# Criss-cross attention: nine slots of x and seven of turned pixels, dummy matmuls at the start, and another order of work between columns and rows

**Profiler page.** One profiled execution on the slowest core, in us unless ns is written; L12 is line 12 of the kernel. 1 busy time (PEld: TensorE's weight loads), 2 busy tenths in 40 slices (PEclk: granted clock), 3 DMA queues, 4 the chain that ended last, 5 costly groups with the idle time before them and its releaser, 6 DMA issues.

```text
span 468.4 us, 12652 instructions; the slowest of 8 cores (457.6 to 468.4 us)
## 1 busy us (share of the span) xinstructions
PE 448.0 (96%) x4912; PEld 422.5 (90%) x4912; DVE 355.6 (76%) x823; ACT 236.1 (50%) x701; POOL 186.7 (40%) x193
## 2 busy tenths in 40 slices
PE   4798999999999998999999999999999999999997
PEld 3586998888888897899999999999999999999996
DVE  3548999888899877677777777777777777777742
ACT  3536777777777767344444444444444444444210
POOL 1534666656666303333333333333333333333330
PEclk9859999999999998999999999999999999999999
DMA  7984799999998983676666666666666666667646
GB/s 183 261 218 128 201 259 258 249 251 252 257 244 237 256 215 99 199 202 198 187 201 189 197 198 194 202 185 211 195 193 193 194 194 194 199 203 203 203 136 202
DMA packets 62683, 96.51 MB, mean 206 GB/s; under 512 B 6304, under 2 KB 43680, under 8 KB 62624
## 3 DMA queue, kind: packets, MB, share of 16 engines
q1 hardware_dynamic: 62624, 95.71, 73.9%
HBM read 76.81 MB, written 18.87 MB: 204 GB/s over the span
## 4 chain that ended last, share of the span: by engine, by line
PE 77%; DMA 13%; issue 3%; SPq 2%; DVE 2%; POOL 1%; ACT 1%; POOLq 0%; DVEq 0%; ACTq 0%
PE v_ps L413 40%; PE y_ps L396 18%; PE score_bank L372 5%; PE v_ps L396 4%; DMA x_turned_more<-x_pix 4%; DMA x_turned<-x_pix 3%; DMA y<-x_grp 2%; PE v_ps L344 2%; PE y_ps L344 2%; PE v_ps L372 2%; DMA y<-x_cols 2%; PE y_ps L350 1%; PE v_ps L350 1%; DMA qk_line<-x_cols 1%; POOL x_lo L753 1%
## 5 line engine op out<-in xcount | busy, mean ns | idle before, releaser
L761 POOL TENSOR_TENSOR y_lo<-y,y_hi 128x384 fp32r<-128x384 f32 x96 | 97.5, 1016 | 202.4 <-ACT y_hi L536 200.4
L413 PE MATMUL v_ps<-y_hi,wv_hi 128*128 128x384 f32 x384 | 131.7, 343 | 0.8 <-DVE y L680 0.8
L413 PE MATMUL v_ps<-y_lo,wv_hi 128*128 128x384 f32 x384 | 129.1, 336 | 0.0
L413 PE MATMUL v_ps<-y_hi,wv_lo 128*128 128x384 f32 x384 | 129.0, 336 | 0.0
L536 ACT CAST y_hi<-y 128x384 fp32r<-128x384 f32 x96 | 49.3, 514 | 102.1 <-PE v_ps L413 85.6
L648 DVE STREAM_TRANSPOSE probs_turned_even<-probs 32x128 f32<-32x128 f32 x297 | 89.4, 301 | 6.0
L673 DVE TENSOR_TENSOR y<-y_ps,y 128x384 f32<-128x384 f32 x96 | 76.5, 868 | 8.4 <-PE y_ps L396 8.4
L396 PE MATMUL y_ps<-probs_turned_even,x_turned 96*64 96x96 f32 x1776 | 82.1, 250 | 0.7 <-DVE probs_turned_even L648 0.7
L396 PEld LDWEIGHTS y_ps<-probs_turned_even,x_turned 96*64 96x64 f32 x1776 | 75.6, 138 | 5.1 <-issue 2.0
L522 ACT ACTIVATE score_bank<-score_bank,small 96x96 f32<-96x96 f32 x144 | 43.2, 300 | 69.6 <-DVE small L624 69.6
L413 PEld LDWEIGHTS v_ps<-y_hi,wv_hi 128*128 128x128 f32 x384 | 72.5, 189 | 4.0 <-DVE y L680 1.2
(11 more groups left out here) (77 smaller groups left out, 573.0 us busy)
## 6 DMA issues: line engine op xcount, KB each, us to landing
x_turned<-x_pix SPq DMA_DIRECT2D x156, 192.0 KB, 5.1
y<-x_grp SPq DMA_DIRECT2D x24, 768.0 KB, 6.2
out<-y SPq DMA_DIRECT2D x46, 384.0 KB, 2.6
arrivals<-x_cols SPq DMA_DIRECT2D x45, 192.0 KB, 6.6
x_turned_more<-x_pix SPq DMA_DIRECT2D x30, 192.0 KB, 6.5
qk<-x_cols SPq DMA_DIRECT2D x30, 192.0 KB, 6.8
y<-x_cols SPq DMA_DIRECT2D x12, 192.0 KB, 8.8
qk_line<-x_cols SPq DMA_DIRECT2D x9, 192.0 KB, 7.3
```

The lines of the kernel that those rows point to most:

```text
L413: mm = pe.matmul(v_ps[m][:, 0:UP], w[:, k, m * P:(m + 1) * P], ys[:, k, :], start=(k == 0 and n == 0), stop=(k == KT - 1 and n == TERMS - 1))
L761: pool.tensor_tensor(y_lo[:, k, :], y[:, k, group(g)], y_hi[:, k, :].bitcast(F32), ALU.subtract)\
```

**Old kernel.**

| | before |
|---|---|
| median of 3 runs (lowest to highest) | 472.02 us (471.75 to 478.44) |
| the profiled execution's own time | 470.12 us |
| span of its slowest core, core 1 | 468.4 us |
| spans of cores 0 to 7 | 461.2, 468.4, 467.2, 461.8, 457.6, 465.6, 466.5, 463.8 us |
| mean granted clock of cores 0 to 7 | 0.995, 0.981, 0.996, 0.996, 1.000, 0.992, 0.991, 0.996 |
| TensorE busy on core 1 | 448.0 us (96% of the span) |
| VectorE, ScalarE, GpSimd busy | 76%, 50%, 40% |
| DMA, core 1 | 96.51 MB, mean 206 GB/s |
| TensorE waiting for ScalarE's high part of x | 8.7 us in 7 waits, longest 5.3 us |
| TensorE waiting for turned pixels | 2.0 us in 5 waits |
| first `values` of row group 1 waiting for VectorE's output of group 0 | 0.8 us |

**Computes.**

```python
q = einsum('bchw,oc->bohw', x, wq) + bq        # 64 channels
k = einsum('bchw,oc->bohw', x, wk) + bk        # 64 channels
v = einsum('bchw,oc->bohw', x, wv) + bv        # 512 channels
att_h = softmax(einsum('bchw,bcgw->bwhg', q, k), axis=-1)   # along each column
out_h = einsum('bchw,bwhg->bchw', v, att_h)
att_w = softmax(einsum('bchw,bchg->bhwg', q, k), axis=-1)   # along each row
out_w = einsum('bchg,bhwg->bchw', v, att_w)
return gamma * (out_h + out_w) + x             # x is (8, 512, 96, 96) f32
```

**Modification.** Slots: `arrivals` holds x chunks from its column C on, in four slots, so with `qk_line` and the four unused ends of `qk` there are nine. The first 512 columns of `arrivals` become a seventh slot of turned pixels (`TURNED`), and two more, not three, are added for the last columns. The x loads run one chunk less ahead of `mix`.

Start: the three small loads are issued by ScalarE. GpSimd zeroes a tile first, and TensorE multiplies zeros into a bank that is written over later, before and between the projections of units 0 and 2.

Turn from columns to rows: the `scores` of unit 25 come behind the `mix` of unit 24. The values of k = 0 (its two high terms for all m, then the low one) and k = 1 of row group 0 come next, with the `turn` of unit 25 inside them, then the `scores` of unit 26 and the `mix` of unit 25. VectorE and ScalarE take their parts in a matching order. `load_rest(0)` is issued ahead of the turned pixels of unit 26, not behind them.

```diff
-    TURNED = 6
+    MORE = 6
+    TURNED = 7
     AHEAD = 6
-    LAST = 3
+    LAST = 2
...
-    SLOTS = 6
+    SLOTS = 5
...
+        zeros = y[:, KT - 1, (EARLY + 1) * UP:(EARLY + 2) * UP]
...
-        x_slots = ([arrivals[:, s * UP:(s + 1) * UP] for s in range(SLOTS - 1)] + [qk_line[:, :]]
+        x_slots = ([arrivals[:, C + s * UP:C + (s + 1) * UP] for s in range(SLOTS - 1)] + [qk_line[:, :]]
...
-            if slot >= TURNED:
-                return x_turned_last[:, slot - TURNED, :]
+            if slot >= MORE:
+                return x_turned_last[:, slot - MORE, :]
...
# SyncE
-            sp.dma_start(bqk_col, bqk).then_inc(small_in, 16)
-            sp.dma_start(bv_col, bv).then_inc(small_in, 16)
-            sp.dma_start(gamma_col, gamma.to_broadcast([P, 1])).then_inc(small_in, 16)
             load_early_x(1, KT - 1)
...
             for t in range(EARLY + 1, AHEAD):
                 for k in range(KT):
-                    load_x(t, k)
-            for t in range((LAST_FROM - TURNED) // LINES):
+                    if t * KT + k < AHEAD * KT - 1:
+                        load_x(t, k)
+            for t in range(COLS - 5):
                 for j in range(LINES):
                     load_turned(t * LINES + j + TURNED)
-                    if t + AHEAD < COLS - 2:
-                        load_x(t + AHEAD, j)
-                    elif COLS - 2 <= t + AHEAD - 1 < COLS:
+                    n = (t + AHEAD) * KT + j - 1
+                    if n < (COLS - 2) * KT:
+                        load_x(n // KT, n % KT)
+                    elif COLS - 2 <= t + AHEAD - 1:
                         load_x(t + AHEAD - 1, j)
...
+            load_rest(0)
             for g in range(ROWS):
                 if COLS + g + 2 < UNITS:
                     for j in range(LINES):
                         load_turned((COLS + g + 2) * LINES + j)
-                if g == 0:
-                    load_rest(0)
...
# TensorE
+            def spin_on_zeros(columns):
+
+                pe.matmul(y_ps[0][0:L, 0:columns], zeros[:, 0:L], zeros[:, 0:columns], start=True, stop=True)
...
-            project(0)
+            pe.wait_ge(pad_zeroed, 1)
+            for _ in range(3):
+                spin_on_zeros(UP)
+            project(0, [0])
+            spin_on_zeros(UP)
+            project(0, range(1, KT))
             project(1, range(0, 2))
             scores(0)
             project(1, range(2, KT))
-            project(2)
+            for k in range(KT - 1):
+                spin_on_zeros(UP // 2)
+                project(2, [k])
+            project(2, [KT - 1])
+            spin_on_zeros(UP // 2)
...
-            scores(COLS + 1)
             for j in range(LINES):
                 mix(COLS, j)
-            turn(COLS + 1)
-            for g in range(ROWS - 1):
+            scores(COLS + 1)
+            for m in range(KT):
+                values(0, 0, m, range(TERMS - 1))
+            for m in range(KT):
+                values(0, 0, m, range(TERMS - 1, TERMS))
+            for m in range(KT):
+                values(0, 1, m)
+                if m == 1:
+                    turn(COLS + 1)
+            scores(COLS + 2)
+            for j in range(LINES):
+                mix(COLS + 1, j)
+            for k in range(2, KT):
+                for m in range(KT):
+                    values(0, k, m)
+            for g in range(1, ROWS - 1):
...
# ScalarE
+            act.dma_start(bqk_col, bqk).then_inc(small_in, 16)
+            act.dma_start(bv_col, bv).then_inc(small_in, 16)
+            act.dma_start(gamma_col, gamma.to_broadcast([P, 1])).then_inc(small_in, 16)
...
             take_column(W - 1)
+            split_wv(2)
+            split_wv(3)
+            split_y(0, 0)
             exps(COLS + 1)
-            split_y(0, 0)
+            split_y(0, 1)
             stage_q(2)
             stage_k(2)
-            split_wv(2)
-            split_y(0, 1)
-            split_wv(3)
...
# VectorE
             take_column(W - 2)
-            row_max(COLS + 1)
             for j in range(LINES):
                 add_row(W + j)
+            row_max(COLS + 1)
+            split_wv(2)
             divide(COLS + 1)
             turn(COLS + 1)
-            split_wv(2)
             split_wv(3)
...
# GpSimd
+            pool.memset(zeros, 0.0).then_inc(pad_zeroed, 1)
+            pool.wait_ge(pad_zeroed, 1)
```

More of the change, by code:

```diff
@@ L71, in build @@
             x_lo = sb("x_lo", [P, KT, UP], F32R, columns_only)
-            x_turned_more = sb("x_turned_more", [P, TURNED - KEPT, C], F32, columns_only)
+            x_turned_more = sb("x_turned_more", [P, MORE - KEPT, C], F32, columns_only)
             probs_turned_odd = sb("probs_turned_odd", [P, LINES, L], F32, columns_only)
@@ L121, in build @@
             t = chunk_at(n)[0]
-            free = ([3, 4, 5, 9] if t == COLS - 1 else [0, 1, 2, 8] if t == COLS - 2 else
+            free = ([2, 3, 4, 8] if t == COLS - 1 else [0, 1, 2, 7] if t == COLS - 2 else
                     [s for s in range(len(x_slots)) if s < SLOTS or t <= COLS - TAIL + s - SLOTS])
@@ L301, in _ @@
                 for k in range(KT):
-                    load_x(t, k)
-            for t in range((LAST_FROM - TURNED) // LINES):
+                    if t * KT + k < AHEAD * KT - 1:
+                        load_x(t, k)
+            for t in range(COLS - 5):
                 for j in range(LINES):
                     load_turned(t * LINES + j + TURNED)
-                    if t + AHEAD < COLS - 2:
-                        load_x(t + AHEAD, j)
-                    elif COLS - 2 <= t + AHEAD - 1 < COLS:
+                    n = (t + AHEAD) * KT + j - 1
+                    if n < (COLS - 2) * KT:
+                        load_x(n // KT, n % KT)
+                    elif COLS - 2 <= t + AHEAD - 1:
                         load_x(t + AHEAD - 1, j)
-            for line in range(LAST_FROM, (COLS + 2) * LINES):
+            for line in range((COLS - 5) * LINES + TURNED, (COLS + 2) * LINES):
                 load_turned(line)
@@ L361, in scores @@
                 if u == 0:
-                    pe.wait_ge(pad_zeroed, 1)
+                    pe.wait_ge(pad_zeroed, 2)
                 if unit_before(u) is not None:
@@ L387, in mix @@
                 if u == 1 and j == 0:
-                    pe.wait_ge(pad_zeroed, 3)
+                    pe.wait_ge(pad_zeroed, 5)
                 if j == 0:
@@ L399, in mix, with values @@
                 mm.then_inc(mix_done, 1)
-            def values(g, k, m):
+            def values(g, k, m, terms=range(TERMS)):
                 if g == 0 and m == 0:
@@ L407, in values @@
                     pe.wait_ge(out_done, (g - 1) * KT + m + 1)
-                for n, (w, ys) in enumerate([(wv_hi, y_hi), (wv_lo, y_hi), (wv_hi, y_lo)]):
+                for n in terms:
+                    w, ys = [(wv_hi, y_hi), (wv_lo, y_hi), (wv_hi, y_lo)][n]
                     if m == 0 and n == 0:
@@ L416, in values, with spin_on_qk @@
                     mm.then_inc(v_done, 1)
-                elif m == KT - 1:
+                elif m == KT - 1 and TERMS - 1 in terms:
                     mm.then_inc(y_used, 1)
-            project(0)
+            def spin_on_zeros(columns):
+                pe.matmul(y_ps[0][0:L, 0:columns], zeros[:, 0:L], zeros[:, 0:columns], start=True, stop=True)
+            def spin_on_qk():
+                pe.matmul(v_ps[0][0:L, 0:UP // 2], qk[:, 0:L], qk[:, 0:UP // 2], start=True, stop=True)
+            pe.wait_ge(pad_zeroed, 1)
[4 more added lines that the diff above has]
+            project(0, range(1, KT))
             project(1, range(0, 2))
@@ L766, in _ @@
             pool.memset(x_turned_more[0:P - L, :, :], 0.0).then_inc(pad_zeroed, 1)
-            pool.wait_ge(pad_zeroed, 3)
+            pool.memset(x_turned_last[0:P - L, 0, :], 0.0).then_inc(pad_zeroed, 1)
+            pool.wait_ge(pad_zeroed, 5)
             for t in range(FIRST, COLS):
```

**Forecast.** The prediction took TensorE to bound the rows and TensorE with DMA the columns, the slowest of eight cores setting the metric. Its terms, 1 + 1.5 + 0.5 + 1.7 + 0.8 = 5.5 us off 472.0, gave 466.5 us, range 461 to 471.

**After the run.** Faster: a run takes 0.59% less time than it did.

| | before | after |
|---|---|---|
| median (lowest to highest) | 473.3 us (469.64 to 521.23), 20 runs | 469.62 us (467.95 to 481.3), 20 runs |
| ratio to before, 95% interval | | 0.9941 (0.9919 to 0.9964) |
| span of the slowest core in the profiled execution | 468.4 us | 471.4 us |
| mean granted clock, cores 0 to 7 | 0.995, 0.981, 0.996, 0.996, 1.000, 0.992, 0.991, 0.996 | 0.996, 0.989, 0.996, 0.989, 0.996, 0.996, 0.989, 0.996 |
| TensorE waiting for VectorE's output of group 0, slowest core | 0.8 us | 1.2 us |

By the ratio the change saves 0.6%, about 2.8 us. It is clear of the measurement's uncertainty and about half of what was forecast.

The account below looks back on a forecast made before the run.

Parts of the forecast that it names:

- the seventh slot of turned pixels: In the columns: one x slot traded for it gives each such load about 1.5 us more lead, saving 1.5 us.
- the turn to the rows: Between columns and rows: values ready once unit 24's sums are in save 1 us of idle and 0.7 us of clock.
- the wait for the rest of row group 0: At row group 0: the 0.8 us wait should go, as its load is put ahead.
- 1 us for the clock: At 20 to 36 us on core 1: dummy matmuls keep the 2.4 GHz level, worth about 1 us to the metric.
- 0.5 us for the small loads: In SyncE's queue: three small loads leave it, saving about 0.5 us.
- nine x slots starve the projections: In the columns: later x chunks hold back turned pixels, losing 0.3 us in each of some 15 units; 475 us.

**Why the prediction was too large.**

The forecast was 5.5 us, the change gave 2.8 us. Of its steps the seventh slot of turned pixels (1.5 us), the turn to the rows (1.7 us) and the wait for the rest of row group 0 (0.8 us) failed: together they gave nothing that could be measured beside the new start.

The main cause of the measured gain is the start. The dummy matmuls keep TensorE's granted clock from falling from 2.4 to 1.2 GHz between 20 and 36 us. The kernel before with the changed start alone took 0.9949 of its time (0.9921 to 0.9978), the whole change 0.9941 (0.9919 to 0.9964), and the change without the dummy matmuls 0.9976 (0.9946 to 1.0006). The four kernels that have the dummy matmuls and load all pixels came to 0.9927 to 0.9949; the two without them, the last one and the kernel before with the new turn alone, came to 0.9976 and 0.9980.

**Start: 1 us for the clock and 0.5 us for the small loads, predicted; about 2.4 us measured (0.5% of 471.3 us).** The prediction expected the dummy matmuls to keep the clock up, but took this to be worth little, as another core was nearly as slow at full clock. The mechanism was right and the size was too small, because it was read from one execution. Over 22 executions of the kernel before, 22% of the cores had a mean granted clock below 0.9865, with spans of 467.5 us on average, and the others 463.6 us. Which cores fall changes from execution to execution, and the metric takes the slowest of eight, so a penalty of 4 us on a fifth of the cores weighs more than one trace shows: in 13 of the 22 executions the slowest core was one with a low clock. With the start alone low clocks fell to 3% of the cores, none of them the slowest of its execution, and the slowest span fell from 469.2 to 467.1 us. The small loads were not tried by themselves. The change without the dummy matmuls keeps them on ScalarE and was no faster than the turn alone (0.9976 and 0.9980), so no gain of theirs is seen, but 0.5 us is too little for these intervals.

In the traces core 1 before ran 20 to 36 us at 0.57 after gaps in its work from 16 us on, and at 1.00 with dummy matmuls in those gaps. Which of the dummy matmuls are needed was not tried. The Trainium skill, page "TensorE: Matmul & The Clock Gate", section "What's actually happening", describes two states of this clock, set by how busy the engine has been recently; the rows agree, with 1.00 before and 0.50 after the gap of 2.63 us shown below.

**Seventh slot of turned pixels: 1.5 us predicted, none measured.** This step failed. With ten x slots and six of turned pixels put back, the changed kernel took 0.9927 of the time before, against 0.9941 with the new slots. The prediction noted that DMA was full and still counted a longer lead as time. But DMA's rate was the limit, and a load that is issued earlier only waits longer: the median landings in `x_turned` went from 5.7 to 6.9 us on the eight cores to 6.9 to 8.9 us, and were 5.8 to 7.1 us again with the slots put back. With half of the turned pixels left out in 13 units, the kernel took 0.9846 and TensorE was busy for 98.9 to 100 of 100 us in the columns, against 93.0 to 99.4 with the change. So the columns wait for DMA's rate; whether bytes or packets set it was not separated. Nor is there a sign that nine x slots starve the projections, as was feared: the trade back gained nothing clear of the intervals. A gain of the one slot and a loss of the other that cancel are not ruled out, as each was not tried alone.

Core 1 after the change was 5.5 us ahead at unit 4 and level at unit 24, which looks as if the full DMA took back what a core gains at the start. The other traces do not bear that out. In the profiled executions of the three kernels without dummy matmuls, seven cores reached unit 4 late, at 38.0 us or after, and then took 123.8 us on average to unit 24; the 17 others took 123.7 us. The cores took 119.4 to 127.9 us for it, whatever their start, so the loss of that lead in one trace is most likely the spread of DMA's pace. That a late start is not caught up fits the 4 us by which cores with a low clock ended later.

The kernels before and after ran 237 to 261 GB/s on a core in the columns at DMA shares of 1.01 to 1.06. The Trainium skill, page "HBM Reference", section "Specifications (TRN2)", gives about 358 GB/s for a core when both cores of a memory domain stream; the rates measured here are lower, and for this kernel they decide.

**Turn: 1 us of idle time and 0.7 us of clock, predicted; 0.9 us measured alone (0.2%, with an interval that reaches none), nothing beside the new start (0.9938 without the new order, 0.9941 with it).** The idle time for the divide of unit 25, 1.7 to 2.0 us on all eight cores before, did give way to one of 0.2 to 1.1 us for ScalarE's part of y. But six of the eight cores now also wait 0.4 to 1.7 us before or in the `mix` of unit 24, where one did before. The new order, however, takes the scores of unit 25 from between the `mix` of unit 23 and that of unit 24, and TensorE then needs the pixels of unit 24 some 0.8 us earlier. Those loads stand in SyncE's queue right behind two of 256 KB for wv. Core 3 of the changed kernel with its slots put back shows the bad case (timelines of SyncE, ScalarE and TensorE, the landing of the first load into `arrivals` for unit 24, then the stretches; the `mix` is its L394):

```profile
158.47 0.90 SPq L279 DMA_DIRECT2D wv_raw<-wv_t  x2
159.43 1.93 SPq L274 DMA_DIRECT2D arrivals<-x_pix  x2
...
168.06 0.72 ACT L530 ACTIVATE wv_hi<-wv_raw,small 128x512 fp32r<-128x512 f32 x1 [0.17 <-DMA wv_raw<-wv_t]
169.63 0.72 ACT L530 ACTIVATE wv_hi<-wv_raw,small 128x512 fp32r<-128x512 f32 x1 [0.85 <-DMA wv_raw<-wv_t]
...
169.99 2.83 PE L394 MATMUL y_ps<-probs_turned_even,arrivals 96*64 96x96 f32 x32 [2.63 <-issue]
```

```profile
L274 SPq DMA_DIRECT2D arrivals<-x_pix x1: 1459/1459/1459, 159.4 to 159.4; - x1
...
DMA to landing us min/median/max: 10.5/10.5/10.5
```

```profile
core 3: us, PE busy (x) PEld busy (x) DVE busy (x) ACT busy (x) POOL busy (x), PEclk, DMA share, GB/s
160.00:167.00 7.00, 6.12 (x128) 5.52 (x128) 4.80 (x11) 5.55 (x15) 0.00 (x0) 1.00 1.02 249
167.00:170.00 3.00, 0.37 (x11) 0.21 (x8) 0.49 (x2) 1.57 (x3) 0.00 (x0) 1.00 0.65 165
170.00:175.00 5.00, 5.00 (x63) 5.00 (x64) 2.55 (x3) 0.35 (x1) 0.00 (x0) 0.50 0.04 14
```

TensorE idles for 2.63 us and resumes 0.36 us after the last part of wv lands; then the clock is 0.50 for five microseconds, another 2.5 us. The trace names no releaser for that wait ("issue"), but the landing does: the first pixels of unit 24 were issued at 159.43 us, right behind the two loads for wv, and landed 10.5 us later, at 169.9 us. The 33.3 us that core 1 of the changed kernel took over the turn, against 29.4 us on core 2, has the same shape: the pixels were issued at 167.00 us, behind two loads for wv, and landed 8.7 us later, at 175.7 us, and the `mix` began at 175.74 us after an idle wait of 1.6 us; the clock was 0.87 from 172 to 185 us. Whether these loads put ahead of those for wv would make the new order pay was not tried.

**The 0.8 us wait for the rest of row group 0: predicted to go; it is 1.2 us.** Over the eight cores it was 0.5 to 1.7 us before and is 1.2 us on each after. The load came in time, but VectorE's transposes for unit 26 stand ahead of its output of group 0 and now end last. The step took the load, which the trace before named as what ended the wait, for the only cause. A wait goes only as far as the next thing that is late.

Three of the terms, then, were priced on waits behind which a second cause lay close (DMA's rate, the pixels of unit 24, VectorE's own order), and the one that paid was priced on one execution of a metric that takes the worst of eight cores.

**What to carry to other kernels.**

Where the metric is the slowest core, price a fault that strikes a core at random by how often it strikes over many executions, not by the core that shows it in one trace. Where DMA is busy all the time, expect another slot or an earlier issue to lengthen the landing and not to save time, as here, where only less to load helped. Before taking away a wait, look up what stands next in the waiting engine's and the releaser's own order.

**What the runs showed of the hardware.**

A gap in TensorE's work of 2.63 us was followed by five microseconds at a granted clock of 0.50, so a late load cost about twice its wait. Short gaps did the same at the start: core 1 before had none longer than 0.7 us between 14 and 21.7 us, and ran the 16 us from 20 us on at 0.57. Dummy matmuls on zeros, before the first projections and in those gaps (there 0.48 us for each pair of records, at full clock), were enough to prevent it on all but 0 to 6% of the cores, where 18 to 27% had a low clock without them.
